# Loading a kernel's first operands in whole rows, with the indices handled first and the low part of x multiplied last

## The chip, the cores and the metric

The kernel runs on one core of a Trainium2 chip. The metric is the device time of one execution in microseconds (us). "KB" here is 1024 bytes, and the GB/s are the profile's own.

## What is computed

`x` has 8 sequences of 128 tokens with 512 features, so 1024 tokens in all. Two layers follow one another, each with a residual. The first is a gated MLP of width 1376 whose three weight matrices carry a low-rank adapter chosen per sequence by an index; the second is one linear layer with an adapter chosen by another index.

```python
def lora_add(base, inp, A, B):                       # per sequence b, adapter of index idx[b]
    t = einsum('bri,bni->bnr', A[idx], inp)          # rank 16
    return base + einsum('bor,bnr->bno', B[idx], t) * 0.5
gate = lora_add(x @ W_gate.T, x, A_gate, B_gate)     # 512 -> 1376
up   = lora_add(x @ W_up.T,   x, A_up,   B_up)
act  = silu(gate) * up
x    = x + lora_add(act @ W_down.T, act, A_down, B_down)
x    = x + x @ W.T + (x @ lora_A[label]) @ lora_B_w.T * 0.5
```

All inputs are float32. The first index array has values from 2 to 6 (out of 16 adapters), the second from 0 to 2 (out of 5). A negative index would count from the end, and the kernel keeps that: it adds the number of adapters to negative values and clamps.

## The kernel before

**Split products.** Every float32 operand is split into a high part, rounded to fp32r, and a low part, the rest. A product is then three TensorE passes: hi·hi, hi·lo and lo·hi. The high part is a cast, made by ScalarE (`nc.scalar.copy`, lines 536 and 539 at the start), the low part a subtraction `raw - hi` by VectorE (the helper `lo`, line 674). So each operand passes through a chain: its DMA, a cast by ScalarE, a subtraction by VectorE, then TensorE.

**Tiling.** x lies transposed in `x_full` as 4 chunks `k` of 128 features by 1024 tokens (512 KB each); its parts are `x_hi` and `x_lo` (both in the tensor that the profile calls `parts`). The 1376 rows of gate and up are 11 chunks `f` of 128 (one of them short, with 96 rows). One chunk's weights for both matrices are 128 x 1024 (512 KB) in `w_raw`, in columns ordered by (k, gate or up, 128); the parts are `w_hi` and `w_lo`. Chunk f = 0 is multiplied first: for each k and for gate and up, three passes over two halves of 512 tokens, so 12 matmuls for each k and 48 in all. Chunk k = 0 of it has its own loop (line 1095), which takes half 0 of the tokens and then half 1; k = 1 to 3 go through `gate_up_chunk` and `product` (line 959), which take hi·hi, hi·lo, lo·hi.

**After the first products.** The short chunk follows (f = 1, `short_chunk`, line 999), 96 matmuls of 256 columns. Its weights hold the adapters' A matrices in their last columns (`early_act` holds the hi and lo parts, lines 547 and 674), so it also makes the adapters' t. VectorE scales that (line 795), it is split again, and the adapter products (line 978) use it. Then come chunk f = 2, chunks 3 to 10 by a seven-product scheme over sums of x chunks (`mix`, line 693), the down projection and the last layer.

**Order.** Every engine runs its own hand-written list in order and waits on semaphores. SyncE (SP) issues all DMAs. At the head: for each k, a quarter of the first weights (128 x 256, rows of 1 KB), then that chunk of x, in two halves (rows of 2 KB) for k = 0 and 1 and whole (rows of 4 KB) for k = 2 and 3; the 16 indices behind the first half of x; then the short chunk's weights. SP then waits until VectorE has wrapped and clamped the indices (`wrap_indices`, lines 764 to 770), reads them into registers, and issues the gathers of the A matrices (line 339), `own`, the weights of f = 2 (line 301, once `w_lo` is done) and the gathers of the B matrices (line 306). ScalarE and VectorE follow the order of arrival: weights quarter, x chunk, next quarter, and so on; VectorE wraps the indices after chunk k = 0. TensorE runs 8 warm-up matmuls on constants (line 1084) before its first product.

Of the kernel before, what the change touches and what calls it, by code (L numbers as in the profile page):

```python
# [12 lines left out]
P = 128  # L13
SEQS = 8
TOK = SEQS * P
HALF = 512
HALVES = TOK // HALF
# [13 lines left out]
LORA_SCALE = 0.5  # L31
X_PIECES = HC + 2
PIECES = HC
PAIRS = (FC - 1) // 2
# [12 lines left out]
def gated_lora_mlp_then_lora_linear(nc, x_t, sequence_indices, own, w_gate_up, w_down, w_one, a_gate_up, a_down, a_one,  # L47
                                    b_gate_up, b_down, b_one, out_t):
    with ExitStack() as ctx:
# [3 lines left out]
        def sem(name):  # L53
            return ctx.enter_context(nc.semaphore(name))
# [62 lines left out]
        def plain(part, s):  # L117
            return part[:, (1 - s) * SLOT:(1 - s) * SLOT + 2 * H]
# [37 lines left out]

        x_loaded = [sem(f"x_loaded{i}") for i in range(X_PIECES)]
        w0_loaded = [sem(f"w0_loaded{k}") for k in range(HC)]
        w_loaded = [sem(f"w_loaded{s}") for s in range(2)]
# [95 lines left out]

        x_pieces = [[slice(0, HALF), slice(HALF, TOK)]] * 2 + [[slice(0, TOK)]] * (HC - 2)

# [15 lines left out]
        def first_banks(f):  # L273

            return psum[:, 2 * f:2 * f + 2, :], psum[:, 4 + 2 * f:6 + 2 * f, :]
# [17 lines left out]
        def _(sp):  # L293
# [29 lines left out]

            piece = 2 * H // PIECES
            i = 0
# [142 lines left out]
        def _(act):  # L468
            piece = 2 * H // PIECES

            def hi_of_b(f):
# [59 lines left out]
            nc.scalar.activation(silu_warm[:, :], warm[0:1, 0:1], ACT.Silu).then_inc(silu_table, 1)  # L531
            i = 0
            for k in range(HC):
                act.wait_ge(w0_loaded[k], 16)
                cols = slice(k * piece, (k + 1) * piece)
                nc.scalar.copy(plain(w_hi, 0)[:, cols], w_raw[:, 0, cols]).then_inc(w_hi_ready, 1)  # L536
                for tok in x_pieces[k]:
                    act.wait_ge(x_loaded[i], 16)
                    nc.scalar.copy(x_hi[:, k, tok], x_full[:, k, tok]).then_inc(x_hi_ready, 1)  # L539
                    i += 1  # L540
            for g in range(2):
# [128 lines left out]
        def _(dve):  # L670
            piece = 2 * H // PIECES
# [88 lines left out]
            def wrap_indices():  # L760
# [10 lines left out]
                last.then_inc(idx_step, 1)  # L771

            i = 0
            for k in range(HC):
                dve.wait_ge(w_hi_ready, k + 1)
                cols = slice(k * piece, (k + 1) * piece)
                lo(plain(w_lo, 0)[:, cols], w_raw[:, 0, cols], plain(w_hi, 0)[:, cols], w_lo_ready)
                for tok in x_pieces[k]:
                    dve.wait_ge(x_hi_ready, i + 1)
                    lo(x_lo[:, k, tok], x_full[:, k, tok], x_hi[:, k, tok], x_lo_ready)  # L780
                    i += 1
# [6 lines left out]
            dve.wait_ge(w_hi_ready, PIECES + 1)  # L788
            lo(plain(w_lo, 0), w_raw[:, 0, :], plain(w_hi, 0), w_lo_ready)

# [8 lines left out]


            mix(T1, mix_full(T3), mix_full(T1))
            mix(T3, mix_full(T2), mix_full(T3))
            lo_of_b(0)
            dve.wait_ge(own_loaded, 16)
# [148 lines left out]
        def _(pe):  # L953
# [131 lines left out]

            pe.wait_ge(w_hi_ready, 1)
            for n, tok in enumerate(x_pieces[0]):
# [31 lines left out]

            pe.wait_ge(w_hi_ready, PIECES + 1)  # L1120
            pe.wait_ge(w_lo_ready, PIECES + 1)
# [191 lines left out]
```

## Time and profile before

| | us |
|---|---|
| Median of 3 runs (lowest, highest) | 232.84 (232.83, 233.43) |
| The profiled execution, its own time | 232.69 |
| Its span, first to last instruction | 230.9 |
| TensorE busy | 224.1 (97% of the span) |
| VectorE, ScalarE busy | 157.7, 108.8 |
| First product of TensorE starts | 6.12 |
| TensorE runs without a gap from | 10.49 |

Between the span and the profiled execution's time lie 1.8 us of launch and end. The granted clock in the records is 1.00 throughout. Times in the views below are counted from the span's start. A view of "landing" counts from the start of a DMA's issue by SP to its completion.

### The profile page before, as it was taken

What the parts mean: (1) busy time and instruction counts of PE and PEld (TensorE: products, weight loads), DVE (VectorE), ACT (ScalarE), POOL (GpSimd) and SP (SyncE); (2) the same over time, 40 slices, a digit from 0 to 9 for tenths busy, and PEclk for the clock granted to TensorE, in tenths of its full rate; (3) what the DMA queues carried; (4) which work ended last, traced back from release to release, by engine and by line L of the source; (5) the groups of instructions that cost most, each with busy time, mean ns of one, the idle gap of its engine ahead of it and who ended that gap; (6) DMA issues with size and microseconds to landing.
All of it is one profiled execution on the core that took longest, in us unless ns stands there. A gap on an engine that the chain in (4) does not pass through costs nothing.

```text
span 230.9 us, 3247 instructions
## 1 busy us (share of the span) xinstructions
PE 224.1 (97%) x1105; PEld 186.9 (81%) x1105; DVE 157.7 (68%) x228; ACT 108.8 (47%) x165; POOL 2.6 (1%) x6
## 2 busy tenths in 40 slices
PE   6699999999999999999999999999999999999995
PEld 1579998877888888887888888888888988888884
DVE  0689999999897989898897684315229990230264
ACT  3585797575554746556664655123253250020320
POOL 1000000000000000000000000000000300000000
DMA  4985141024423223240204312593500100000027
GB/s 150 336 280 192 32 150 55 26 70 146 144 53 113 72 94 86 81 122 22 92 3 112 105 45 71 173 360 105 185 32 24 45 0 3 0 0 0 3 81 282
DMA packets 16304, 22.77 MB, mean 99 GB/s; under 512 B 2594, under 2 KB 10690, under 8 KB 16290
## 3 DMA queue, kind: packets, MB, share of 16 engines
q1 hardware_dynamic: 16290, 22.59, 30.2%
q8 instruction: 8, 0.13, 0.2%
q14 instruction: 6, 0.05, 0.1%
HBM read 20.48 MB, written 2.10 MB: 98 GB/s over the span
## 4 chain that ended last, share of the span: by engine, by line
PE 94%; DMA 2%; SPq 1%; DVE 1%; ACT 0%; issue 0%
PE psum L959 39%; PE psum L1010 34%; PE psum L999 5%; PE psum L1178 4%; PE psum L1023 4%; PE psum L1199 2%; PE psum L1247 2%; DMA full<-x_t 2%; PE psum L969 2%; PE psum L978 1%; PE psum L1262 1%; DVE parts L674 1%; SPq L327 0%; SPq L330 0%; ACT parts L539 0%
## 5 line engine op out<-in xcount | busy, mean ns | idle before, releaser
L1010 PE MATMUL psum<-parts,w_hi 128*128 128x512 f32 x224 | 70.0, 393 | 0.0
L959 PE MATMUL psum<-parts,w_hi 128*128 128x512 f32 x176 | 47.4, 391 | 1.4 <-DVE parts L674 1.4
L1010 PEld LDWEIGHTS psum<-parts,w_hi 128*128 128x128 f32 x224 | 39.9, 189 | 7.3 <-issue 0.4
L1010 PE MATMUL psum<-parts,w_lo 128*128 128x512 f32 x112 | 43.7, 390 | 0.0
L959 PEld LDWEIGHTS psum<-parts,w_hi 128*128 128x128 f32 x176 | 32.6, 188 | 8.5 <-ACT w_hi L536 1.8
L674 DVE TENSOR_TENSOR w_lo<-w_raw,w_hi 128x256 fp32r<-128x256 f32 (+4 forms) x45 | 22.0, 508 | 25.1 <-ACT w_hi L611 21.1
L959 PE MATMUL psum<-parts,w_lo 128*128 128x512 f32 x88 | 27.1, 389 | 0.0
L1010 PEld LDWEIGHTS psum<-parts,w_lo 128*128 128x128 f32 x112 | 21.0, 188 | 4.6
L674 DVE TENSOR_TENSOR parts<-full,parts 128x1024 fp32r<-128x1024 f32 (+1 forms) x18 | 19.7, 1103 | 6.7 <-ACT parts L539 3.7
L959 PE MATMUL psum<-early_act,w_hi 128*128 128x512 f32 x88 | 23.7, 391 | 0.0
L743 DVE TENSOR_TENSOR full<-psum,full 128x512 f32<-128x512 f32 x24 | 16.5, 687 | 5.7 <-ACT full L512 3.3
L959 PEld LDWEIGHTS psum<-parts,w_lo 128*128 128x128 f32 x88 | 16.5, 188 | 3.5
L959 PEld LDWEIGHTS psum<-early_act,w_hi 128*128 128x128 f32 x88 | 16.2, 188 | 3.3 <-issue 0.2
L611 ACT CAST w_hi<-w_raw 128x384 fp32r<-128x384 f32 x10 | 5.1, 514 | 25.9 <-PE psum L959 25.9
L1023 PEld LDWEIGHTS psum<-t_both,b_stacks 96*128 96x128 f32 x64 | 11.6, 189 | 3.3 <-DVE b_stacks L674 1.1
L674 DVE TENSOR_TENSOR b_stacks<-b_raw,b_stacks 32x1024 fp32r<-32x1024 f32 x11 | 13.3, 1216 | 1.4 <-ACT b_stacks L477 1.3
L959 PE MATMUL psum<-early_act,w_lo 128*128 128x512 f32 x44 | 13.6, 389 | 0.0
L477 ACT CAST b_stacks<-b_raw 96x1024 fp32r<-96x1024 f32 x11 | 11.4, 1050 | 3.5 <-DMA b_raw<-b_gate_up 2.6
L1023 PE MATMUL psum<-t_both,b_stacks 96*128 96x256 f32 x64 | 13.0, 287 | 0.0
L999 PE MATMUL psum<-parts,early_act 128*128 128x256 f32 x96 | 11.8, 283 | 0.0
L999 PEld LDWEIGHTS psum<-parts,early_act 128*128 128x128 f32 x96 | 11.7, 192 | 0.1
L928 DVE TENSOR_TENSOR full<-psum,full 128x1024 f32<-128x1024 f32 x4 | 4.8, 1220 | 10.0 <-PE psum L1199 9.9
(105 smaller groups left out, 284.1 us busy)
## 6 DMA issues: line engine op xcount, KB each, us to landing
w_raw<-w_gate_up SPq DMA_DIRECT2D x10, 512.0 KB, 3.4
b_raw<-b_gate_up SPq DMA_DIRECT2D x72, 48.0 KB, 2.0
full<-x_t SPq DMA_DIRECT2D x6, 512.0 KB, 7.2
w_raw<-w_down SPq DMA_DIRECT2D x11, 256.0 KB, 2.8
out_t<-full SPq DMA_DIRECT2D x7, 256.0 KB, 2.3
full<-x_t SPq DMA_DIRECT2D x4, 256.0 KB, 4.8
w_raw<-w_one SPq DMA_DIRECT2D x4, 256.0 KB, 2.8
b_raw<-b_gate_up SPq DMA_DIRECT2D x8, 96.0 KB, 2.4
```

Source lines behind the costliest of these rows:

```text
L477: nc.scalar.copy(b_stack[:, slot, :], b_raw[0:STACK, slot, :]).then_inc(b_hi_ready, 1)
L611: nc.scalar.copy(ring_hi[slot][:, 0:H - P], raw[:, 0:H - P]).then_inc(down_hi_ready, 1)
L674: nc.vector.tensor_tensor(out, raw, hi.bitcast(F32), ALU.subtract).then_inc(ready, 1)
L743: return nc.vector.tensor_tensor(out, bank, out, ALU.add).then_inc(ready, 1)
L928: nc.vector.tensor_tensor(x_full[:, c, :], at, x_full[:, c, :], ALU.add).then_inc(x1_ready, 1)
L959: mm = nc.tensor.matmul(out[:, n, :], w, v[:, n, :], start=first and w is w_h and v is v_h, stop=False)
L969: mm = nc.tensor.matmul(t_banks[:, n, j * PAIR:(j + 1) * PAIR], a, v[:, n, j * PAIR:(j + 1) * PAIR], start=k == 0 and j == 0 and v is x1_h ...
L999: mm = nc.tensor.matmul(out, w[:, k, g, q, :], v[:, k, tok], start=k == 0 and j == 0 and w is short_hi and v is x_hi, stop=k == HC - 1 and ...
L1010: mm = nc.tensor.matmul(out, w, v[k], start=first and k == 0 and w is w_h and v is v_hi, stop=closes and k == 1 and w is w_l, skip_group_c ...
L1023: mm = nc.tensor.matmul(out[:, j * PAIR:(j + 1) * PAIR], b_stack[:, s, (2 * q + g) * P:(2 * q + g + 1) * P], t_stacks[g][:, q * PAIR:(q + ...
L1178: mm = nc.tensor.matmul(t_banks[:, n, :], a, v[0:rows, n, :], start=first and v is act_hi[f], stop=last and v is act_lo[f])
L1199: mm = nc.tensor.matmul(banks(c)[:, n, j * PAIR:(j + 1) * PAIR], w[:, q, c * P:(c + 1) * P], v[:, n, j * PAIR:(j + 1) * PAIR], start=False ...
```

## The change

SP's list at the head becomes: x chunk 0 whole (rows of 4 KB), the first 256 columns of the weights, the indices, the other 768 columns in one DMA (rows of 3 KB), then x chunks 1 to 3 whole, then the short chunk's weights. That is 8 DMAs where there were 12, with the same bytes.

VectorE wraps the indices first of all. It then also rounds the first 256 weight columns itself (a new `tensor_copy`), which ScalarE did before; ScalarE starts with x chunk 0 (cast in two halves as before), then casts the 768 columns, then x chunks 1 to 3. x chunk 1 is now cast and subtracted in one piece of 1024 instead of two of 512.

TensorE multiplies k = 1 to 3 in the order w_hi·x_hi, w_lo·x_hi, w_hi·x_lo, each over gate and up and both halves, with a wait ahead of each pass instead of all waits ahead of the chunk. Further down VectorE's list, two `mix` operations change places with the low part of f = 2's weights. SP waits for `w_lo_ready` 2 instead of 4 ahead of loading f = 2.

```diff
@@ sync @@
-            for k in range(HC):
-                sp.dma_start(w_raw[:, 0, k * piece:(k + 1) * piece],
-                             w_gate_up[0, :, k * piece:(k + 1) * piece]).then_inc(w0_loaded[k], 16)
-                for tok in x_pieces[k]:
-                    sp.dma_start(x_full[:, k, tok], x_t[k * P:(k + 1) * P, tok]).then_inc(x_loaded[i], 16)
-                    if i == 0:
-                        sp.dma_start(idx_raw[:, :, :].rearrange("p t b -> p (t b)"), sequence_indices).then_inc(idx_loaded, 16)
-                    i += 1
+            load_x(0)
+            load_first_w(0)
+            sp.dma_start(idx_raw[:, :, :].rearrange("p t b -> p (t b)"), sequence_indices).then_inc(idx_loaded, 16)
+            load_first_w(1)
+            for k in range(1, HC):
+                load_x(k)
@@ scalar @@
             for k in range(HC):
-                act.wait_ge(w0_loaded[k], 16)
-                cols = slice(k * piece, (k + 1) * piece)
-                nc.scalar.copy(plain(w_hi, 0)[:, cols], w_raw[:, 0, cols]).then_inc(w_hi_ready, 1)
+                if k == 1:
+                    act.wait_ge(w0_loaded[1], 16)
+                    cols = w0_pieces[1]
+                    nc.scalar.copy(plain(w_hi, 0)[:, cols], w_raw[:, 0, cols]).then_inc(w_hi_ready, 1)
@@ vector @@
+            wrap_indices()
+            cols = w0_pieces[0]
+            dve.wait_ge(w0_loaded[0], 16)
+            nc.vector.tensor_copy(plain(w_hi, 0)[:, cols], w_raw[:, 0, cols]).then_inc(w0_hi_ready, 1)
+            dve.wait_ge(w0_hi_ready, 1)
+            lo(plain(w_lo, 0)[:, cols], w_raw[:, 0, cols], plain(w_hi, 0)[:, cols], w_lo_ready)
...
-                if k == 0:
-                    wrap_indices()
@@ tensor @@
-                pe.wait_ge(w_hi_ready, k + 1)
-                pe.wait_ge(w_lo_ready, k + 1)
-                pe.wait_ge(x_hi_ready, X_PIECES - HC + k + 1)
-                pe.wait_ge(x_lo_ready, X_PIECES - HC + k + 1)
-                for g, out in enumerate(first_banks(0)):
-                    mm = gate_up_chunk(k, 0, g, out)
+                pe.wait_ge(w_hi_ready, 1)
+                pe.wait_ge(x_hi_ready, k + 2)
+                for w, v in ((w_hi, x_hi), (w_lo, x_hi), (w_hi, x_lo)):
+                    if w is w_lo:
+                        pe.wait_ge(w_lo_ready, PIECES)
+                    if v is x_lo:
+                        pe.wait_ge(x_lo_ready, k + 2)
```

SP, the DMAs at the head, before:

```order
L327 DMA w_raw<-w_gate_up 128x256
L330 DMA full<-x_t 128x512
L332 DMA idx_raw<-sequence_indices 1x16
L330 DMA full<-x_t 128x512
L327 DMA w_raw<-w_gate_up 128x256
L330 DMA full<-x_t 128x512 x2
L327 DMA w_raw<-w_gate_up 128x256
L330 DMA full<-x_t 128x1024
L327 DMA w_raw<-w_gate_up 128x256
L330 DMA full<-x_t 128x1024
L334 DMA w_raw<-w_gate_up 128x1024
```

The same place of SP after the change:

```order
L326 DMA full<-x_t 128x1024
L329 DMA w_raw<-w_gate_up 128x256
L333 DMA idx_raw<-sequence_indices 1x16
L329 DMA w_raw<-w_gate_up 128x768
L326 DMA full<-x_t 128x1024 x3
L337 DMA w_raw<-w_gate_up 128x1024
```

The indices stay third in the queue, with 640 KB ahead of them instead of 384 KB; x chunk 1 now has 1024 KB ahead of it.

VectorE (DVE), the head of its list before, where each `w_lo` and `parts` is the low part of a piece of weights or of x:

```order
L674 TENSOR_TENSOR w_lo<-w_raw,w_hi 128x256
L674 TENSOR_TENSOR parts<-full,parts 128x512 x2
L764 TENSOR_SCALAR idx_wrap<-idx_raw 1x8 x2
L767 ISA idx_sum<-idx_raw,idx_wrap 1x32
L770 TENSOR_SCALAR idx<-idx_sum 1x8 x2
L674 TENSOR_TENSOR w_lo<-w_raw,w_hi 128x256
L674 TENSOR_TENSOR parts<-full,parts 128x512 x2
L674 TENSOR_TENSOR w_lo<-w_raw,w_hi 128x256
L674 TENSOR_TENSOR parts<-full,parts 128x1024
```

The head of VectorE's list after:

```order
L762 TENSOR_SCALAR idx_wrap<-idx_raw 1x8 x2
L765 ISA idx_sum<-idx_raw,idx_wrap 1x32
L768 TENSOR_SCALAR idx<-idx_sum 1x8 x2
L774 CAST w_hi<-w_raw 128x256
L672 TENSOR_TENSOR w_lo<-w_raw,w_hi 128x256
L672 TENSOR_TENSOR parts<-full,parts 128x512 x2
L672 TENSOR_TENSOR w_lo<-w_raw,w_hi 128x768
L672 TENSOR_TENSOR parts<-full,parts 128x1024 x3
```

The five index operations moved to the front, a cast of the first weights is new behind them, and the low parts of the other weights are one piece ahead of x chunk 1.

TensorE (PE), where chunk k = 1 begins, before:

```order
L959 MATMUL psum<-parts,w_hi 128x512 [waits x_hi_ready,x_lo_ready,w_lo_ready,w_hi_ready]
L959 MATMUL psum<-parts,w_hi 128x512 x3
L959 MATMUL psum<-parts,w_lo 128x512 x2
L959 MATMUL psum<-parts,w_hi 128x512 x4
L959 MATMUL psum<-parts,w_lo 128x512 x2
```

The same place after:

```order
L1112 MATMUL psum<-parts,w_hi 128x512 [waits x_hi_ready,w_hi_ready]
L1112 MATMUL psum<-parts,w_hi 128x512 x3
```

The first four matmuls of the chunk no longer wait for the low part of x.

## Rows read from the trace of the kernel before

**Rows 1.** The page: busy time by engine, and shares of the last chain.
```profile
PE 224.1 (97%) x1105; PEld 186.9 (81%) x1105; DVE 157.7 (68%) x228; ACT 108.8 (47%) x165; POOL 2.6 (1%) x6
...
PE 94%; DMA 2%; SPq 1%; DVE 1%; ACT 0%; issue 0%
```

**Rows 2.** The chain that ended last, in order: start us, us, what.
```profile
8.39 0.63 ACT parts L539
...
9.05 1.31 DVE parts L674 x2
...
10.49 8.54 PE psum L959 x36
19.04 10.07 PE psum L999 x84
```

**Rows 3.** Timeline, TensorE and indices: start us, us, engine line op [idle before <-releaser].
```profile
1.32 3.48 PE L1084 MATMUL psum<-warm 128*128 128x512 bf16 x8 [1.32 <-POOL warm L410]
...
6.12 0.70 PE L1095 MATMUL psum<-parts,w_hi 128*128 128x512 f32 x2 [1.31 <-ACT parts L539]
...
7.27 0.23 DVE L764 TENSOR_SCALAR idx_wrap<-idx_raw 1x8 int32<-1x8 int32 x2
...
7.72 0.23 DVE L770 TENSOR_SCALAR idx<-idx_sum 1x8 int32<-1x8 int32 x2
...
8.49 0.61 PE L1095 MATMUL psum<-parts,w_hi 128*128 128x512 f32 x2
```

**Rows 4.** Timeline: SP's first issue, and casts of ScalarE that waited for a transfer.
```profile
0.74 0.39 SPq L327 DMA_DIRECT2D w_raw<-w_gate_up  x1
...
10.87 1.05 ACT L539 CAST parts<-full 128x1024 fp32r<-128x1024 f32 x1 [0.94 <-DMA full<-x_t]
...
13.88 1.48 ACT L547 CAST early_act<-w_raw 128x1536 fp32r<-128x1536 f32 x1 [0.32 <-DMA w_raw<-w_gate_up]
```

**Rows 5.** DMA issues at 2.03 and at 13.54: count, KB, us to landing.
```profile
full<-x_t SPq DMA_DIRECT2D x1, 256.0 KB, 4.0
...
w_raw<-w_gate_up SPq DMA_DIRECT2D x1, 512.0 KB, 3.3
```

**Rows 6.** A later burst: its issues, then landings of those at 147.0, 147.4, 147.9.
```profile
146.48 0.90 SPq L322 DMA_DIRECT2D w_raw<-w_one  x2
147.43 1.97 SPq L388 DMA_DIRECT2D full<-x_t  x4
...
w_raw<-w_one SPq DMA_DIRECT2D x1, 256.0 KB, 4.0
...
full<-x_t SPq DMA_DIRECT2D x1, 512.0 KB, 6.3
...
full<-x_t SPq DMA_DIRECT2D x1, 512.0 KB, 7.1
```

**Rows 7.** Instructions of single lines: ns min/median/max, first and last start.
```profile
L539 ACT CAST parts<-full x6: 617/621/1054, 5.4 to 12.5; 128x512 fp32r<-128x512 f32 x4, 128x1024 fp32r<-128x1024 f32 x2
L674 DVE TENSOR_TENSOR w_lo<-w_raw,w_hi x5: 419/424/1221, 3.6 to 20.2; 128x256 fp32r<-128x256 f32 x4, 128x1024 fp32r<-128x1024 f32 x1
```

**Rows 8.** Timeline, 14 to 34 us: the first and last links of the adapters' chain.
```profile
15.39 1.76 DVE L674 TENSOR_TENSOR early_act<-w_raw,early_act 128x1536 fp32r<-128x1536 f32 x1 [0.57 <-ACT early_act L547]
...
27.44 1.22 DVE L674 TENSOR_TENSOR t_both<-sums,t_both 32x1024 fp32r<-32x1024 f32 x1
...
28.95 1.12 PE L978 MATMUL psum<-t_both,b_stacks 96*128 96x256 f32 x8
```

**Rows 9.** Windows: stretch, us, PE PEld DVE ACT POOL busy, clock, DMA share, GB/s.
```profile
5.00:6.00 1.00, 0.00 (x0) 0.00 (x0) 0.00 (x0) 0.62 (x1) 0.00 (x0) 1.00 0.64 204
...
13.00:14.00 1.00, 1.00 (x6) 0.69 (x5) 0.92 (x3) 0.69 (x2) 0.00 (x0) 1.00 0.98 286
...
15.00:16.00 1.00, 1.00 (x6) 0.82 (x5) 0.60 (x1) 0.69 (x3) 0.00 (x0) 1.00 1.01 389
...
150.00:151.00 1.00, 1.00 (x6) 0.83 (x5) 0.00 (x0) 0.00 (x0) 0.00 (x0) 1.00 0.88 272
```

More of the change, by code:

```diff
@@ L31 @@
 LORA_SCALE = 0.5
-X_PIECES = HC + 2
-PIECES = HC
+PIECES = 2
 PAIRS = (FC - 1) // 2
@@ L155, in gated_lora_mlp_then_lora_linear @@
         t_one = b_raw[0:GROUP, 0, :]
-        x_loaded = [sem(f"x_loaded{i}") for i in range(X_PIECES)]
-        w0_loaded = [sem(f"w0_loaded{k}") for k in range(HC)]
+        x_loaded = [sem(f"x_loaded{i}") for i in range(HC)]
+        w0_loaded = [sem(f"w0_loaded{k}") for k in range(PIECES)]
+        w0_hi_ready = sem("w0_hi_ready")
         w_loaded = [sem(f"w_loaded{s}") for s in range(2)]
@@ L254, in gated_lora_mlp_then_lora_linear @@
         engines = ctx.enter_context(nc.Block())
-        x_pieces = [[slice(0, HALF), slice(HALF, TOK)]] * 2 + [[slice(0, TOK)]] * (HC - 2)
+        w0_pieces = [slice(0, 2 * P), slice(2 * P, 2 * H)]
+        x_pieces = [[slice(0, HALF), slice(HALF, TOK)]] + [[slice(0, TOK)]] * (HC - 1)
         out_pieces = [(o, slice(n * HALF, (n + 1) * HALF)) for o in range(HC) for n in range(HALVES)]
@@ L322, in load_one, with load_x, load_first_w @@
                 sp.dma_start(one_raw[k], w_one[k * P:(k + 1) * P, :]).then_inc(one_loaded[k], 16)
-            piece = 2 * H // PIECES
-            i = 0
-            for k in range(HC):
-                sp.dma_start(w_raw[:, 0, k * piece:(k + 1) * piece],
-                             w_gate_up[0, :, k * piece:(k + 1) * piece]).then_inc(w0_loaded[k], 16)
-                for tok in x_pieces[k]:
-                    sp.dma_start(x_full[:, k, tok], x_t[k * P:(k + 1) * P, tok]).then_inc(x_loaded[i], 16)
-                    if i == 0:
-                        sp.dma_start(idx_raw[:, :, :].rearrange("p t b -> p (t b)"), sequence_indices).then_inc(idx_loaded, 16)
-                    i += 1
+            def load_x(k):
+                sp.dma_start(x_full[:, k, :], x_t[k * P:(k + 1) * P, :]).then_inc(x_loaded[k], 16)
+            def load_first_w(i):
+                sp.dma_start(w_raw[:, 0, w0_pieces[i]], w_gate_up[0, :, w0_pieces[i]]).then_inc(w0_loaded[i], 16)
+            load_x(0)
[4 more added lines that the diff above has]
+                load_x(k)
             sp.dma_start(w_raw[:, 1, :], w_gate_up[1, :, :]).then_inc(short_loaded, 16)
@@ L468, in _ @@
         def _(act):
-            piece = 2 * H // PIECES
             def hi_of_b(f):
@@ L670, in _ @@
         def _(dve):
-            piece = 2 * H // PIECES
             def lo(out, raw, hi, ready):
@@ L771, in wrap_indices @@
                 last.then_inc(idx_step, 1)
+            wrap_indices()
[4 more added lines that the diff above has]
+            lo(plain(w_lo, 0)[:, cols], w_raw[:, 0, cols], plain(w_hi, 0)[:, cols], w_lo_ready)
             i = 0
             for k in range(HC):
-                dve.wait_ge(w_hi_ready, k + 1)
-                cols = slice(k * piece, (k + 1) * piece)
-                lo(plain(w_lo, 0)[:, cols], w_raw[:, 0, cols], plain(w_hi, 0)[:, cols], w_lo_ready)
+                if k == 1:
+                    cols = w0_pieces[1]
+                    dve.wait_ge(w_hi_ready, 1)
+                    lo(plain(w_lo, 0)[:, cols], w_raw[:, 0, cols], plain(w_hi, 0)[:, cols], w_lo_ready)
                 for tok in x_pieces[k]:
-                    dve.wait_ge(x_hi_ready, i + 1)
+                    i += 1
+                    dve.wait_ge(x_hi_ready, i)
                     lo(x_lo[:, k, tok], x_full[:, k, tok], x_hi[:, k, tok], x_lo_ready)
-                    i += 1
-                if k == 0:
-                    wrap_indices()
             for g in range(2):
@@ L798, in t_of_short @@
                 lo_of_t(g, t_stacks[g], t_full)
+            dve.wait_ge(x_lo_ready, HC + 1)
             mix(T1, mix_full(T3), mix_full(T1))
             mix(T3, mix_full(T2), mix_full(T3))
+            dve.wait_ge(w_hi_ready, 2)
+            lo(plain(w_lo, 0), w_raw[:, 0, :], plain(w_hi, 0), w_lo_ready)
             lo_of_b(0)
@@ L1084, in _ @@
                 nc.tensor.matmul(psum[:, 7, :], warm[:, 0:P], warm[:, :], start=True, stop=True)
-            pe.wait_ge(w_hi_ready, 1)
+            pe.wait_ge(w0_hi_ready, 1)
             for n, tok in enumerate(x_pieces[0]):
@@ L1097, in _ @@
             for k in range(1, HC):
-                pe.wait_ge(w_hi_ready, k + 1)
-                pe.wait_ge(w_lo_ready, k + 1)
-                pe.wait_ge(x_hi_ready, X_PIECES - HC + k + 1)
-                pe.wait_ge(x_lo_ready, X_PIECES - HC + k + 1)
-                for g, out in enumerate(first_banks(0)):
-                    mm = gate_up_chunk(k, 0, g, out)
+                pe.wait_ge(w_hi_ready, 1)
[5 more added lines that the diff above has]
+                        pe.wait_ge(x_lo_ready, k + 2)
+                    for g, out in enumerate(first_banks(0)):
+                        cols = slice((2 * k + g) * P, (2 * k + g + 1) * P)
+                        for n in range(HALVES):
+                            mm = nc.tensor.matmul(out[:, n, :], plain(w, 0)[:, cols], v[:, k, n * HALF:(n + 1) * HALF],
+                                                  start=False, stop=False)
             mm.then_inc(first_products_done, 1)
@@ L1118, in _ @@
                 mm.then_inc(t_done, 1)
-            pe.wait_ge(w_hi_ready, PIECES + 1)
+            pe.wait_ge(w_hi_ready, 2)
             pe.wait_ge(w_lo_ready, PIECES + 1)
```

6 lines of the change are left out of this document (1 added, 5 removed).

## The prediction, made before the changed kernel was run

> **What bounds the kernel now.** I read the page first: TensorE is busy 97% of the span and makes 94% of the chain that ended last [rows 1]. So only what moves TensorE's work, or the start of it, counts. The chain in order of time [rows 2] shows where that start is: from 10.49 us on, TensorE's groups follow one another to the end without a gap; ahead of it stand the DMA of x chunk 1 (landed by 8.39), a cast and two subtractions. The head is therefore the only place where this change can win or lose, and a microsecond there is a microsecond of the total, as long as the operands of the next stages come early enough too.
>
> The timeline [rows 3] shows the head from TensorE's side. The warm-ups end at 4.80. The first product waits for the cast of x and starts at 6.12; its 12 matmuls for k = 0 end at 9.10 (8.49 + 0.61). Then TensorE idles until 10.49, since k = 1 waits for its last low part, which VectorE ends at 10.36 (9.05 + 1.31 [rows 2]). The 36 matmuls of k = 1 to 3 take 8.54 to 19.04. One matmul of 512 columns costs about 0.228 (groups of two last 0.61 with their modelled end, but 12 such in a row advance by 2.74; 36 would take 8.2, and 0.3 of the 8.54 is a small wait ahead of k = 2). I keep 8.2 as the lower price and 8.54 as the upper.
>
> Last the transfers. The casts of ScalarE that waited give landing times: 1024 KB had landed by 8.39 [rows 2], 1920 KB by 10.87 and all 3072 KB by 13.88 [rows 4]. The second x half, issued at 2.03 with 4.0 to landing [rows 5], made 640 KB at 6.03.
>
> **The change, part by part.** The sum is made of three gates, of which the latest sets the time at which TensorE runs through; after it come the 36 matmuls. Before, TensorE reached the short chunk (line 999) at 19.04.
>
> *Landing times.* This is the unknown of the change. The bytes are the same, so whole rows can only help by speed. What needs to land: 640 KB (x chunk 0, first weights) for the first product, 1536 KB (with the rest of the weights and x chunk 1) for k = 1, 3072 KB for the short chunk.
> - By the landing curve of the run before, 640 KB come at 6.03, 1536 KB at about 9.8 (between 1024 KB at 8.39 and 1920 KB at 10.87), 3072 KB at 13.88.
> - The other end: a 512 KB load in whole 4 KB rows alone took 3.3 to landing [rows 5], and the stretch from 10.87 to 13.88 landed 1152 KB, 1.3 us per 512 KB. That gives x chunk 0 at 0.74 + 3.3 = 4.0, 640 KB at 4.4, 1536 KB at 6.7, 3072 KB at 10.6.
> - Between them lies the nearest row in kind, a burst with four x chunks in 4 KB rows behind one another [rows 6]. Its first issue is at 146.48; 512 KB had landed at 151.0 (147.0 + 4.0), 1024 KB at 153.7 (147.4 + 6.3), 1536 KB at 155.0 (147.9 + 7.1), so 4.5, 7.2 and 8.5 after the first issue. From a first issue at 0.74 [rows 4] that gives x chunk 0 at 5.2, 1024 KB at 8.0, 1536 KB at 9.3, and by 1.3 per 512 KB 3072 KB at about 13.1; 640 KB, a quarter of the way from 512 to 1024, at 5.9.
>
> I take the burst. Its slow first stretch is also that of the head: the windows show 204 GB/s at 5 to 6 us with the queues busy 0.64, and 272 GB/s at 0.88 in the burst, against 389 GB/s for the lone load [rows 9]. Whole rows seem to fill the queues better, but what lands last lags in both.
>
> The Trainium skill's page "DMA: Bandwidth & Descriptors" (Specifications) speaks against this part: it puts the smallest transfer that runs at line rate at 512 B, so that rows of 1 and 2 KB would already be as fast as rows of 4 KB. The trace disagrees at that size: while the gathers' 512 B rows ran, the queues were full at 286 GB/s, against 389 with 4 KB rows [rows 9]. For 1 and 2 KB rows this is open; if the page holds for them, the landing curve stays, which is the second rival below.
>
> *First gate, the start of k = 0.* The weights' cast moves to VectorE, behind the index operations. These last 0.68 (7.27 to 7.95 [rows 3]) and now stand on the path, since the indices are third in the queue and land about with the first weights. The cast by VectorE has no row. A subtraction of the same 128 x 256 took 0.42 [rows 7] and is the upper end; half a streaming part is the lower, since 0.42 for 256 and 1.22 for 1024 columns leave a fixed 0.15 and thus 0.29. I take 0.35, nearer to a kind of operation that certainly exists here. So TensorE starts at 5.9 + 0.68 + 0.35 + 0.05 = 7.0, which is 0.9 later than before: the weights' quarter used to be ready first, now it is last. With the 2.98 that the 12 matmuls took, k = 0 is over at 10.0. The ends: 5.5 and 8.5 for the fast curve.
>
> The Trainium skill's page "VectorE: DVE Perf Modes" (What auto-detection actually checks) says that a one-source operation whose operands are both in SBUF runs at two elements per cycle even in fp32. By it the cast would be at the lower end, 0.29, and the start 0.06 earlier; no run here has yet shown such a cast.
>
> *Second gate, the start of k = 1.* It waits for x chunk 1's high part only: landing plus a cast of 1024 columns, 1.05 [rows 7]. 9.3 + 1.05 + 0.05 = 10.4. The weights are ready by then: 1024 KB at 8.0, a ScalarE cast of 768 columns at 0.84 (between 0.40 for 256 and 1.05 for 1024), and a subtraction of 0.95, over at 9.8. The low part of x is needed only 8 matmuls later, at 12.2; VectorE has it at 10.4 + 1.23 = 11.6. Moving it last thus takes 1.3 off the wait for this chunk, and the 1536 KB instead of 1024 KB that must land take 0.9 back. k = 2 and 3 land 1.3 apart while TensorE needs 2.74 for each, so nothing waits there: 36 matmuls at 0.228 are 8.2.
>
> *Sum.* TensorE reaches the short chunk at 10.4 + 8.2 = 18.6 instead of 19.04: 0.4 less.
>
> *Third gate, the stages behind.* The short chunk is the next to be late. In the run before its weights landed at 13.88, VectorE began on them at 15.39 and worked without a gap until the low part of t was ready at 28.66, and TensorE took it at 28.95 [rows 8]. With 0.3 to 0.45 of slack, TensorE cannot reach the short chunk sooner than 3.2 after VectorE begins on it. At 13.1 + 1.5 for the cast that is 14.6 + 3.2 = 17.8, under 18.6: no cost. The indices are ready sooner (6.6 instead of 7.95), and with them SP's gathers of A, the load of f = 2 and the gathers of B. The two swapped `mix` operations cost nothing: the same three operations end at the same time, and f = 2 is multiplied from 31 us on. From there each stage moves with TensorE. So 232.69 - 0.4 = 232.3. The profiled execution lies 0.15 below the median of 232.84.
>
> **Rivals.**
> 1. *The head loses its slow stretch* (fast curve). For it: the queues were busy only 0.64 of 5 to 6 us [rows 9] while DMAs waited, and there are now 8 with fewer packets. Against: the burst had whole rows and was slow for 5 us. Start at 5.5, k = 0 over at 8.5, x chunk 1 ready at 7.8: 8.5 + 8.2 = 16.7, a gain of 2.3, 230.4. Half of the way, 231.2, is likelier than all of it.
> 2. *The landing curve stays*. Per byte the burst landed hardly sooner than the head: 1024 KB at 7.2 after its first issue, against 7.65 (8.39 - 0.74) in the head. Then k = 1 starts at 9.8 + 1.1 = 10.9 and the short chunk at 19.1: 232.7, no change.
> 3. *Slower: the indices hold VectorE.* VectorE's first instruction now waits for the 64 bytes of indices, and all its work stands behind: the cast, without which TensorE can't start, and every low part. In the run before they were used at 7.27 without a wait, with 384 KB ahead of them; that is all the trace says, and now 640 KB are ahead. TensorE would start 1.1 after they land, and reach the short chunk 2.98 + 8.2 later. It loses if they land after 6.8. At 7.7 the short chunk is reached at 20.0, 0.9 late: 233.6. An idle TensorE could also lose its clock: the 8 warm-ups took 3.48, 0.43 each, which is 512 columns at 1.2 GHz, the first products 0.23, at 2.4 GHz. The idle time before the first product grows from 1.3 to 2.2 in my forecast and to 4.0 here; k = 0 at the lower level would cost 12 x 0.2 = 2.4 more.
> 4. *The change does not do what it says*: if the first product, 0.9 later, were the last gate, the low part moved last would bring nothing. At 7.0 + 2.98 it is 0.4 under the second gate; a start 0.4 later ties them. This lies within the range.
>
> **The numbers.** A measurement of this kernel tells about 0.3% from no change, which is 0.7 us, so faster means under 232.14. My forecast (burst curve, 231.7 to 232.7) gets 0.45, of which 0.19 lies under that line and 0.26 above; rival 1 0.24, faster; rival 2 0.14, the same; rival 3 0.17, slower. Faster 0.43, same 0.40, slower 0.17. The range goes from half of rival 1 and a little more, 230.9, to where rival 3 begins to bite with a spread like the 0.6 of the runs shown, 233.4.
>
> **What would show it.** Right: the first product near 7.0 behind VectorE's cast; the DMA of x chunk 1 as the releaser ahead of ScalarE's cast near 9.3; k = 1 from 10.4 on hi·hi before the low part exists; the short chunk at 18.6. Rival 1 shows as x chunk 0 landing before 4.7 and DMA shares near 1.0 from 3 us on; rival 2 as x chunk 1 landing near 9.8; rival 3 as a long wait of VectorE's index operation for its DMA. The prediction is wrong if the short chunk's operands release line 1003, or if a gap appears ahead of line 982, as the third gate has little slack.

## The result, and the profile after

The changed kernel took 231.21 us in the median of 22 runs (230.56 to 232.62), the kernel before 232.62 in as many runs beside it (232.15 to 233.43). The ratio is 0.9945, with a 95% interval of 0.9932 to 0.9957: faster by 0.55%, clear of no change. The profiled execution took 231.20 (span 229.4), 1.49 less than the one before. 232.3 had been forecast, with a range of 230.9 to 233.4, and the time lies inside that range. The size of the gain was missed: 0.4 was forecast, three to four times that was found.

The page after: busy times, and the shares of the last chain [rows 1].

```profile
PE 224.0 (98%) x1105; PEld 187.0 (81%) x1105; DVE 157.6 (69%) x226; ACT 107.7 (47%) x161; POOL 2.6 (1%) x6
...
PE 96%; DMA 2%; DVE 0%; SPq 0%; issue 0%
```

TensorE does the same work. The chain in order of time says where the 1.49 went [rows 2] (start us, us, what):

```profile
1.19 4.34 DMA w_raw<-w_gate_up
...
5.56 0.30 DVE w_hi L774
...
5.91 3.17 PE psum L1099 x12
9.08 0.05 issue
9.13 8.43 PE psum L1112 x36
17.55 10.07 PE psum L1003 x84
27.63 0.96 PE psum L982 x8
```

The short chunk (line 1003) is reached at 17.55 instead of 19.04, which is the 1.49 of the total. The chain now runs back through the first 256 weight columns and VectorE's cast; k = 0 ends at 9.08 and k = 1 starts at 9.13, where there was a hole of 1.4. The timeline of the head has the other gates [rows 3, 4] (start us, us, engine line op, idle before and what ended it):

```profile
4.09 1.14 ACT L540 CAST parts<-full 128x512 fp32r<-128x512 f32 x2 [1.85 <-DMA full<-x_t]
4.34 0.23 DVE L762 TENSOR_SCALAR idx_wrap<-idx_raw 1x8 int32<-1x8 int32 x2 [4.34 <-DMA idx_raw<-sequence_indices]
...
5.56 0.29 DVE L774 CAST w_hi<-w_raw 128x256 fp32r<-128x256 f32 x1 [0.52 <-DMA w_raw<-w_gate_up]
...
7.93 1.05 ACT L540 CAST parts<-full 128x1024 fp32r<-128x1024 f32 x1 [0.51 <-DMA full<-x_t]
...
9.02 3.80 DVE L672 TENSOR_TENSOR parts<-full,parts 128x1024 fp32r<-128x1024 f32 x3 [0.61 <-ACT parts L540]
...
11.92 1.48 ACT L547 CAST early_act<-w_raw 128x1536 fp32r<-128x1536 f32 x1 [0.36 <-DMA w_raw<-w_gate_up]
```

x chunk 0 landed at 4.1, the indices at 4.3, the first weights at 5.5, x chunk 1 at 7.9 and the short chunk's weights at 11.9. x chunk 0 had been put at 5.2, the last two at 9.3 and 13.1. The low part of x chunk 1 exists only at 10.25, so k = 1 did start 1.1 ahead of it.

The windows show where the transfers are faster [rows 9] (stretch, us, PE PEld DVE ACT POOL busy, clock, DMA share, GB/s):

```profile
3.00:4.00 1.00, 1.00 (x4) 0.44 (x3) 0.00 (x0) 0.00 (x0) 0.00 (x0) 1.00 0.67 247
4.00:5.00 1.00, 0.57 (x3) 0.01 (x1) 0.59 (x5) 0.91 (x2) 0.00 (x0) 1.00 0.57 214
5.00:6.00 1.00, 0.09 (x1) 0.10 (x1) 0.44 (x3) 0.23 (x1) 0.00 (x0) 1.00 0.91 362
6.00:7.00 1.00, 1.00 (x5) 0.54 (x5) 1.00 (x3) 0.42 (x1) 0.00 (x0) 1.00 1.01 411
```

At 5 to 6 us the queues move 362 GB/s where they moved 204. At 3 to 5 us they are still slow, 247 and 214 GB/s with 0.67 and 0.57 busy.

### The profile page after: what moved, and what is told of

The parts are those of the page before. It is cut to its first block, busy times and chain, and to the rows that moved or that the text cites. A ratio compares the mean times of both kernels' runs of the same rounds, so it can differ in the third digit from the quotient of the medians.

```text
span 229.4 us, 3234 instructions
## 1 busy us (share of the span) xinstructions
PE 224.0 (98%) x1105; PEld 187.0 (81%) x1105; DVE 157.6 (69%) x226; ACT 107.7 (47%) x161; POOL 2.6 (1%) x6
## 4 chain that ended last, share of the span: by engine, by line
PE 96%; DMA 2%; DVE 0%; SPq 0%; issue 0%
PE psum L963 36%; PE psum L1014 34%; PE psum L1003 5%; PE psum L1188 4%; PE psum L1112 4%; PE psum L1027 4%; PE psum L1209 3%; PE psum L1257 2%; DMA w_raw<-w_gate_up 2%; PE psum L973 2%; PE psum L1099 1%; PE psum L982 1%; PE psum L1272 1%; DVE full L954 0%; SPq L326 0%; DVE w_hi L774 0%
## 5 line engine op out<-in xcount | busy, mean ns | idle before, releaser
L1014 PE MATMUL psum<-parts,w_hi 128*128 128x512 f32 x224 | 70.0, 394 | 0.0
L1014 PEld LDWEIGHTS psum<-parts,w_hi 128*128 128x128 f32 x224 | 40.0, 189 | 7.3 <-issue 0.4
L1014 PE MATMUL psum<-parts,w_lo 128*128 128x512 f32 x112 | 43.7, 390 | 0.0
L963 PE MATMUL psum<-parts,w_hi 128*128 128x512 f32 x152 | 40.7, 390 | 0.0
L672 DVE TENSOR_TENSOR w_lo<-w_raw,w_hi 128x512 fp32r<-128x512 f32 (+5 forms) x43 | 21.7, 525 | 21.3 <-ACT w_hi L611 21.1
L963 PEld LDWEIGHTS psum<-parts,w_hi 128*128 128x128 f32 x152 | 28.3, 188 | 5.7
L1014 PEld LDWEIGHTS psum<-parts,w_lo 128*128 128x128 f32 x112 | 21.1, 188 | 4.6
L963 PE MATMUL psum<-parts,w_lo 128*128 128x512 f32 x76 | 23.4, 390 | 0.0
L963 PEld LDWEIGHTS psum<-parts,w_lo 128*128 128x128 f32 x76 | 14.3, 188 | 3.0
```

The source lines that it names most:

```text
L963: mm = nc.tensor.matmul(out[:, n, :], w, v[:, n, :], start=first and w is w_h and v is v_h, stop=False)
L1014: mm = nc.tensor.matmul(out, w, v[k], start=first and k == 0 and w is w_h and v is v_hi, stop=closes and k == 1 and w is w_l, skip_group_c ...
```

## The experiments

Twelve kernels, the changed one among them, ran on three chips, in sets of four. The texts ahead of them speak of theories: A is the one of gates and landing times that explains the gain, C is the one of TensorE's clock. Each ratio is to the kernel before on the same chip.

### Undoing one part at a time

**Narrow rows.** The order of the transfers is kept, their pieces are those of before.

```diff
-                sp.dma_start(x_full[:, k, :], x_t[k * P:(k + 1) * P, :]).then_inc(x_loaded[k], 16)
+                for tok in x_rows[k]:            # two halves for k = 0 and 1
+                    sp.dma_start(x_full[:, k, tok], x_t[k * P:(k + 1) * P, tok]).then_inc(x_loaded[k], 16)
```

(and the 768 weight columns as three DMAs of 256)

> The changed kernel with its order of transfers kept, but in the pieces of the kernel before: x chunks 0 and 1 in halves (rows of 2 KB), the weights in quarters (rows of 1 KB). Theory A, the gain comes from whole rows landing sooner (1536 KB at 7.9 us instead of about 9.8): here x chunk 1 lands at 9.3 or later, TensorE begins k = 1 at 10.4 or later, and the time is that of the kernel before within 0.5 us, ratio 0.998 to 1.002. Theory B, the order of the engines' work brings the gain and the row width nothing: x chunk 1 lands near 8, k = 1 starts near 9.2, ratio 0.994 to 0.995.

233.06, ratio 1.0003 (0.9965 to 1.0041): the whole gain is gone. But its profile shows three differences at once. ScalarE's cast of x chunk 1 waited for its DMA until 9.32 instead of 7.93, as theory A has it. The indices landed at 5.45 instead of 4.34, so their handling stood ahead of the first product, which started at 6.40 instead of 5.91. And TensorE's clock fell in k = 0. The timeline of this kernel, then its windows (PE PEld DVE ACT POOL, clock, DMA share, GB/s):

```profile
5.45 0.23 DVE L766 TENSOR_SCALAR idx_wrap<-idx_raw 1x8 int32<-1x8 int32 x2 [5.45 <-DMA idx_raw<-sequence_indices]
...
7.46 1.99 PE L1103 MATMUL psum<-parts,w_hi 128*128 128x512 f32 x4
9.25 1.05 PE L1103 MATMUL psum<-parts,w_lo 128*128 128x512 f32 x2
9.32 1.04 ACT L544 CAST parts<-full 128x1024 fp32r<-128x1024 f32 x1 [2.19 <-DMA full<-x_t]
...
6.00:7.00 1.00, 0.60 (x3) 0.44 (x4) 0.97 (x5) 0.71 (x1) 0.00 (x0) 1.00 0.69 191
...
8.00:9.00 1.00, 1.00 (x4) 0.80 (x3) 0.88 (x2) 0.00 (x0) 0.00 (x0) 0.50 1.03 332
```

The granted clock is 0.50, which is 1.2 GHz, from about 7.6 to 11; TensorE had been idle from 4.6 to 6.4 and had then run its first four products at nearly full pace (the next group starts 1.06 later). The four matmuls from 7.46 advance by 0.45 each (the next group starts at 9.25) instead of 0.23, and k = 0 ends at 11.1. The third set tries to separate clock and landing. Four of the 12 runs have a low stretch in their record, by their mean clock of about 0.993 (this one, at 233.09, and three from 234.92 to 235.15). The other eight have a median of 232.46, against 232.70 for the runs of the kernel before that have none.

**All waits ahead of each chunk.** TensorE's order for k = 1 to 3 as before.

```diff
+                pe.wait_ge(w_lo_ready, PIECES)
+                pe.wait_ge(x_lo_ready, k + 2)
+                for g, out in enumerate(first_banks(0)):
+                    mm = gate_up_chunk(k, 0, g, out)
```

> The changed kernel with TensorE's order of k = 1 to 3 as before (hi*hi, hi*lo, lo*hi, all four waits ahead of each chunk). In the changed kernel's profile VectorE has the low part of x chunk 1 at 10.25 us and TensorE starts k = 1 at 9.13. Theory A (the gates of the prediction): k = 1 starts at 10.3, the short chunk is reached 1.1 to 1.2 later, ratio to before 0.999 to 1.0. Rival: some of the lost time was slack, since the stages behind TensorE had little room; then less than 0.6 is lost, ratio below 0.997.

232.21, ratio 0.9972 (0.9951 to 0.9993), so about half of the gain is left by the medians. Its chain:

```profile
9.02 1.05 ACT parts L540
10.07 0.09 issue
10.16 8.43 PE psum L963 x36
18.59 10.07 PE psum L1003 x84
```

x chunk 1 landed at 7.71 and its low part was ready at 10.0, so k = 1 started at 10.16, 1.0 later than in the changed kernel's profile and 1.2 later than it could have (high part at 8.76, k = 0 over at 8.9). In the profile that is theory A's size; the ratio lies between theory and rival. Its runs also spread less (231.97 to 233.17) than those of the changed kernel, which would fit if a late k = 0 hides behind this wait; no run shows that by itself.

**ScalarE casts the first weights, ahead of x.**

```diff
+            act.wait_ge(w0_loaded[0], 16)
+            nc.scalar.copy(plain(w_hi, 0)[:, first], w_raw[:, 0, first]).then_inc(w0_hi_ready, 1)
             for k in range(HC):
```

> The changed kernel with the first 256 weight columns cast by ScalarE ahead of x chunk 0, as before. The weights land at 5.5 us there, so ScalarE holds x chunk 0 (landed 4.1) until 5.5 + 0.4 and the first product starts at 6.6 instead of 5.9. Theory A: the start of k = 0 is the gate next to that of k = 1 (9.08 against 9.0 in the profile), so all of the 0.65 is lost: ratio 0.997 to 0.998. Rival: the start of k = 0 has slack against x chunk 1 and less than 0.2 is lost, ratio 0.994 to 0.995.

232.79, ratio 0.9982 (0.9954 to 1.0010). The median comes close to theory A, the profile doesn't: the first product started at 6.17, not at 6.6, since the weights had landed at 5.1, but the first four took twice their time, and k = 0 lasted until 10.57. From its timeline and its chain:

```profile
6.17 1.19 PE L1100 MATMUL psum<-parts,w_hi 128*128 128x512 f32 x2 [1.25 <-ACT parts L543]
7.16 1.05 PE L1100 MATMUL psum<-parts,w_lo 128*128 128x512 f32 x2
...
6.17 4.40 PE psum L1100 x12
10.57 8.18 PE psum L1113 x36
18.75 10.07 PE psum L1004 x84
```

4.40 for the 12 matmuls against 3.17 is 1.2 of clock, more than the late start. Here the record of the granted clock says 1.00 all the time; the matmuls' own spacing (7.16 to 8.01 for two, 0.43 each, as in the warm-ups) is the evidence. So the run doesn't tell what the cast's place costs by itself.

**Indices wrapped behind chunk k = 0.**

```diff
-            wrap_indices()
             cols = w0_pieces[0]
...
+                if k == 0:
+                    wrap_indices()
```

> The changed kernel with the index operations behind the low parts of chunk k = 0 again. TensorE's first gates don't move (in the changed kernel the indices were wrapped at 5.0, before the first weights had landed at 5.5). SP's gathers start 2.5 us later and the A matrices land near 16 instead of 13.7. Theory A (third gate): VectorE's chain from the short chunk to the low part of t gets a hole of 1 to 1.4 and TensorE waits ahead of the adapters for 0.5 to 1.0: ratio 0.997 to 0.999. Rival: the stages behind have room, nothing changes: ratio 0.994 to 0.995.

232.57, ratio 0.9978 (0.9955 to 1.0002): theory A. The profile shows the third gate biting, not at the A matrices, as I had it (they landed at 14.2), but at the B matrices. Timeline, 19 to 31 us:

```profile
22.07 2.00 ACT L478 CAST b_stacks<-b_raw 96x1024 fp32r<-96x1024 f32 x2 [3.73 <-DMA b_raw<-b_gate_up]
...
24.40 1.23 DVE L797 SCALAR_TENSOR_TENSOR sums<-psum,own_sb 32x1024 f32<-32x1024 f32 x1
...
28.22 1.19 PE L983 MATMUL psum<-t_both,b_stacks 96*128 96x256 f32 x8 [0.90 <-ACT t_both L484]
```

SP's gathers came 2.5 later, ScalarE waited 3.73 for the B matrices, VectorE reached t (line 797) at 24.40, about 1.3 after TensorE had finished t (48 matmuls of 0.122 behind 17.24), and TensorE waited 0.90 ahead of the adapters. This kernel had reached the short chunk sooner than the changed one (17.24). Of the 1.8 won there over the kernel before (19.04), 1.2 was given back 10 us later; the indices at the head are what lets the whole of it count.

### The loads alone, and the clock

**The changed kernel again,** as anchor.

> The changed kernel itself, as the anchor of this chip. In the first set the 12 matmuls of k = 0 took 3.1 us in one profile and 4.2 in another (0.43 each, the lower clock level) although the rest of the head was alike. Theory C (clock): the clock rises at some time between the warm-ups and the end of k = 0, and the changed kernel, which has no slack between k = 0 and k = 1, pays for a late rise: runs near 231.0 and runs near 232.5, ratio 0.993 to 0.996. Rival: the spread comes from the landing of the transfers, and a profile with a late k = 1 shows its products at 0.23 each.

231.94, ratio 0.9951 (0.9921 to 0.9981). Five of its 12 runs lie between 232.6 and 232.9, four between 231.09 and 231.20 and one at 230.43, which is the profiled one: x chunk 1 landed at 7.29, k = 1 started at 8.55.

**Three more warm-ups** (`WARM_UP = 11`).

> The changed kernel with 11 warm-up matmuls instead of 8, so that TensorE is busy up to about 6.0 us, past the cast of the first weights (5.4 to 5.9). Theory C: the clock is up when k = 0 begins in more of the runs; the first product starts 0.1 to 0.6 later, which costs less than it saves: runs above 232 become rare, median 230.8 to 231.2, ratio 0.992 to 0.994. Rival (landing theory): the spread stays and the later start costs 0.2 to 0.5, ratio 0.996 or more.

231.27, ratio 0.9919 (0.9891 to 0.9946), 11 runs from 230.64 to 231.98. With the repeat in the third set that is 23 runs, none above 232.0, against 10 of 34 of the changed kernel. That is what theory C forecast. It doesn't show the clock as the cause, as no profile of the changed kernel with 8 warm-ups caught a slow k = 0 (both profiles have 3.17) and the record reads 1.00 in its late runs. Whether the mean gains is not shown either: the repeat's ratio is no better than the changed kernel's. Its profile also shows the other source of spread, a late landing: x chunk 1 came at 8.74, k = 1 started at 9.93 and the run took 231.91, with all products at full pace.

**The same on the kernel before.**

> The kernel before with 11 warm-up matmuls instead of 8. There TensorE idled 1.4 us between k = 0 and k = 1 (9.10 to 10.49), so a slow k = 0 was partly hidden. Theory C: the warm-ups bring at most 0.3 us, ratio 0.998 to 1.0. Rival: the clock costs both kernels the same, then the gain is that of the pair above, 0.3% or more.

233.42, ratio 1.0011 (0.9981 to 1.0040): nothing gained, as theory C has it. But the profile doesn't tell why. Its head was 0.13 sooner than before (short chunk at 18.91); then the B matrices landed at 23.15 instead of 21.81, and TensorE waited 0.32 ahead of the adapters.

**The DMAs alone.** The kernel before with the new list of transfers:

```diff
+            load_x(0)
+            sp.dma_start(w_raw[:, 0, 0:2 * P], w_gate_up[0, :, 0:2 * P]).then_inc(w0_loaded[0], 16)
...
-                act.wait_ge(w0_loaded[k], 16)
+                act.wait_ge(w0_loaded[min(k, 1)], 16)
```

> The kernel before with the changed kernel's DMAs alone (whole rows, their order); casts, subtractions and index operations in the old order. Gates by the durations of the profiles: ScalarE casts the first weights at 5.5, the first product starts at 6.5; VectorE wraps the indices at 7.9, has the low parts of x chunk 1 at 10.4, and TensorE starts k = 1 at 10.5, as before. Theory A: the sooner landing alone brings nothing, ratio 0.998 to 1.001, and the gain needs the reordering of VectorE and TensorE. Rival: whole rows carry the gain, ratio 0.996 or less.

232.65, ratio 0.9981 (0.9956 to 1.0007), not told from no change. Its profile:

```profile
5.47 0.40 ACT L535 CAST w_hi<-w_raw 128x256 fp32r<-128x256 f32 x1 [3.23 <-DMA w_raw<-w_gate_up]
...
7.71 1.14 ACT L538 CAST parts<-full 128x512 fp32r<-128x512 f32 x2 [0.49 <-DMA full<-x_t]
...
6.54 4.77 PE psum L1094 x12
11.31 8.16 PE psum L958 x36
```

x chunk 1 landed at 7.7, as in the changed kernel, but ScalarE had stood 3.23 on the first weights with x chunk 0 long there, the first product started at 6.54, and k = 0 took 4.77 at the lower clock. Without that the low parts of x chunk 1, ready at 9.85, would have been the gate, half a microsecond under the 10.49 of before. So faster loads alone bring at most a third of the gain by this profile. The new order alone, with the old pieces, shows no gain either (1.0003 above, 1.0012 below). The full gain needs both.

### Row width against the number of DMAs, with 11 warm-ups

**The anchor,** 11 warm-ups.

> The changed kernel with 11 warm-ups once more, as the anchor of this chip, so that the three others are compared without the clock's luck. All theories: 0.992 to 0.994, no run above 232.2.

231.63, ratio 0.9951 (0.9933 to 0.9969), runs from 231.15 to 231.97: no late run, as expected, but less gain than the 0.992 to 0.994 expected. x chunk 1 landed at 8.31.

**Narrow rows with 11 warm-ups** (the edit of the first experiment).

> As the anchor, but x chunks 0 and 1 in halves of 512 tokens (rows of 2 KB) and the weights in quarters (rows of 1 KB). Without warm-ups to 6 us this lost the whole gain, but with k = 0 at the lower clock level. Theory A: x chunk 1 lands at 9.3 instead of 7.5 to 8.7, k = 1 starts 0.6 to 1.5 later than in the anchor: ratio 0.995 to 0.998. Theory C alone (the clock made the loss): ratio within 0.001 of the anchor's.

232.64, ratio 1.0012 (0.9977 to 1.0048). The profiled run, at 232.17 one of the faster ones, has all products but the first two at full pace and x chunk 1 at 8.83, so k = 1 started at 10.02, 0.5 after the anchor's. x chunk 0 landed at 4.19, as with whole rows (4.14): what narrow pieces cost came behind it. They cost 0.6 in that pair of profiles and 1.0 in the medians; the expected range was missed on the slow side. Part of the 1.0 is clock, since the warm-ups did not hold it: three runs above 234.5 have the low stretch in their record (0.993). The other nine have a median of 232.28, 0.65 above the anchor.

Such low stretches follow the pieces. On the three chips 21 of 101 runs of the kernel before have one, and 10 of 36 of the three other kernels with narrow pieces; of the 126 runs with whole rows or 64-row loads, those of the result included, none has. Why is open.

**Whole rows, but x chunks 0 and 1 in two DMAs of 64 rows each.**

```diff
+                for row in x_rows[k]:            # 0:64 and 64:128 for k = 0 and 1
+                    sp.dma_start(x_full[row, k, :], x_t[k * P + row.start:k * P + row.stop, :]).then_inc(x_loaded[k], 16)
```

> As the anchor, but x chunks 0 and 1 each come as two DMAs of 64 whole rows (4 KB) instead of one of 128: two more DMAs, the same row width. Theory A (row width): x chunk 1 lands as in the anchor, within 0.3 us; ratio within 0.001 of the anchor's. Rival (the number of DMAs, thus the time at which x chunk 1 is issued, decides): x chunk 1 lands as late as in the next kernel, and the ratio is that kernel's.

233.08, ratio 1.0013 (0.9996 to 1.0031). Theory A falls in the form in which I had written it: the rows are as wide as in the anchor and the gain is gone all the same. The timeline and two windows of this kernel:

```profile
0.74 1.22 SPq L328 DMA_DIRECT2D full<-x_t  x2
...
5.61 1.14 ACT L542 CAST parts<-full 128x512 fp32r<-128x512 f32 x2 [3.37 <-DMA full<-x_t]
...
9.34 1.05 ACT L542 CAST parts<-full 128x1024 fp32r<-128x1024 f32 x1 [1.17 <-DMA full<-x_t]
...
2.00:3.00 1.00, 1.00 (x3) 1.00 0.85 164
...
7.00:8.00 1.00, 1.00 (x5) 1.00 1.02 234
```

x chunk 0 landed at 5.6, 1.5 later than whole, and x chunk 1 at 9.3. The queues are full (share 1.02) at 234 GB/s, where the changed kernel moves 401 at 7 to 8 us, and each of the two half loads takes SP 0.6 to issue instead of 0.39. So two loads of 64 partitions are slower than one of 128, and this run can't serve to separate row width from the number of DMAs. That stays open. In these profiles one DMA of 128 whole rows lands x chunk 1 soonest of the three forms (8.31, against 8.83 and 9.34), though whole loads alone already spread from 7.3 to 8.7. The Trainium skill has this as a rule: "DMA: Bandwidth & Descriptors" (Rules for kernel authors) advises one transfer of 128 partitions over two of disjoint halves, since these serialize. The trace agrees that one transfer is better: the two halves cost 0.6% of the kernel. Whether it is because they serialize, no run here tells.

**A new order, meant to beat both.** First weights ahead of x chunk 0 and cast before the indices are wrapped, the next 256 columns ahead of x chunk 1, the last 512 behind it; 10 warm-ups.

```diff
-        w0_pieces = [slice(0, 2 * P), slice(2 * P, 2 * H)]
+        w0_pieces = [slice(0, 2 * P), slice(2 * P, 4 * P), slice(4 * P, 2 * H)]
-            load_x(0)
             load_first_w(0)
+            load_x(0)
```

> A version meant to beat both: the first 256 weight columns are issued ahead of x chunk 0 and cast before the indices are wrapped, the next 256 come right ahead of x chunk 1, the last 512 behind it; 10 warm-ups. By the gates: weights at 3.1, x chunk 0 at 4.5, first product at 5.2 to 5.6 instead of 5.4 to 5.9; x chunk 1 has 256 KB less ahead of it, k = 1 at 8.4. The short chunk's operands (second and third gate near 16.3) leave room for 0.3 to 0.6 over the anchor: ratio 0.990 to 0.992. Rival: the slow first stretch of the transfers is one of time, x chunk 0 behind the weights lands at 5.3 or later, and the start is no sooner: ratio as the anchor's or 0.002 worse.

231.47, ratio 0.9942 (0.9919 to 0.9965), runs from 231.31 to 231.88: as the anchor's, where 0.990 to 0.992 was expected. The weights landed at 3.18, but x chunk 0 behind them only at 5.03, so the first product started at 5.79, later than the anchor's 5.45. x chunk 1 landed at 7.63, which made k = 1 sooner; the next gate took that back. Its chain:

```profile
5.79 2.97 PE psum L1100 x12
...
8.83 8.44 PE psum L1113 x36
17.27 10.07 PE psum L1004 x84
27.34 0.35 issue
27.69 1.19 PE psum L983 x8
```

It reached the short chunk at 17.27, 0.67 ahead of the anchor, and took 231.49 against 231.55: it waited 0.35 ahead of the adapters. The short chunk's weights landed at 12.8, behind the last weights and x chunks, VectorE began on them at 14.34, and its list ran without a hole up to t. The prediction's third gate, the short chunk no sooner than 3.2 behind VectorE's start, gives 17.54 and thus a wait of 0.27.

### One number for all of them

Time of the profiled execution minus the start of the short chunk, by the chains:

| kernel | short chunk at | time | difference |
|---|---|---|---|
| before | 19.04 | 232.69 | 213.65 |
| changed | 17.55 | 231.20 | 213.65 |
| changed, again | 16.91 | 230.43 | 213.52 |
| all waits ahead | 18.59 | 232.18 | 213.59 |
| ScalarE casts first weights | 18.75 | 232.37 | 213.62 |
| 11 warm-ups | 18.34 | 231.91 | 213.57 |
| 11 warm-ups, again | 17.94 | 231.55 | 213.61 |
| 64-row loads | 18.94 | 232.53 | 213.59 |
| narrow rows, 11 warm-ups | 18.47 | 232.17 | 213.70 |
| narrow rows | 19.35 | 233.09 | 213.74 |
| loads alone | 19.47 | 233.05 | 213.58 |
| new order | 17.27 | 231.49 | 214.22 |
| before, 11 warm-ups | 18.91 | 233.12 | 214.21 |
| indices wrapped late | 17.24 | 232.03 | 214.79 |

Eleven profiles, over a range of 2.7 us, agree within 0.22: the head is paid one for one. The last three are those in which TensorE waited ahead of the adapters (0.35, 0.32 and 0.90); each also shows 1.19 instead of 0.96 for the eight adapter products behind the wait.

## Why the prediction was right, and where it was not

**That the head alone counts** was right while no wait stands behind it, and is shown by the table.

**Landing times: the step that failed.** I took the burst behind the MLP as the nearest row and put x chunk 1 at 9.3; it landed at 7.9 (7.3 to 8.7 over the profiles with whole loads). x chunk 0 was put at 5.2 and came at 4.1, the time of the lone 512 KB load that I had set as the other end. This term made most of the miss: with 7.9 in its place the second gate stands at 9.0, the short chunk at 17.2, and the gain would be 1.8. The row had been ill chosen: the first 512 KB of that burst were no x chunk but two loads of 256 KB, 128 rows of 2 KB, and its 4.5 for them did not carry over. The first rival, the fast curve, was nearer, but by half: x chunk 0 landed before 4.7 as it says, while the DMA share was 0.67 and 0.57 at 3 to 5 us instead of near 1.0. Its halfway value of 231.2 is the measured median, and that is luck, as no working led to the half. The range held because it was wide enough for this rival.

**The 36 matmuls and k = 0.** 8.2 was kept as the lower price, with 0.3 of the 8.54 taken off as a wait ahead of k = 2. The changed kernel took 8.43 without such a wait, so only 0.1 of it was one. With 8.43 the forecast itself would have been a gain of 0.2. The 12 matmuls of k = 0 took 3.17 instead of 2.98. These two terms are what lies between 1.8 and the measured 1.49.

**First gate.** 7.0 was forecast, 5.91 measured. 0.4 of it is the landing of the weights (5.5 for 5.9). 0.7 is the index operations, which I had put on the path behind weights and indices that land together; the indices landed at 4.3, over a microsecond ahead of the weights that were issued before them, and were wrapped by 5.0. The cast took 0.29 where I took 0.35, which is the lower end. By the Trainium skill's page "VectorE: DVE Perf Modes" (What auto-detection actually checks) a one-source operation with source and destination in SBUF runs in the 2x mode. The trace agrees: 0.27 to 0.29 in the ten profiles that have this cast on VectorE, against 0.42 for the subtraction of the same size. In two other profiles (all waits ahead, and 11 warm-ups again) the weights had landed by the time the index operations were over, so there these did stand on the path.

**Second gate.** Its form was right: the high part of x alone released k = 1 in the profiles with 11 warm-ups (whole, narrow and 64-row loads). In the changed kernel it stands next to the end of k = 0, 8.98 against 9.08, so the two gates that rival 4 wanted apart by 0.4 are tied, and either being late shows in the time.

**Third gate.** It was no cost in the changed kernel, as forecast (VectorE was idle for 0.53 ahead of t), and the late indices, the new order and the kernel before with 11 warm-ups show how near it is. I had tied it to the short chunk's weights alone; SP's gathers of B stand in it as well.

**Rival 3, the slow side,** did not come by the indices in the changed kernel; with narrow rows it did in part (indices at 5.45). Its second half, the clock, came by itself in three profiles of other kernels: products of k = 0 ran at 1.2 GHz, which cost 1.2 to 1.6 us against 3.17, where 2.4 had been put for all 12. It had been priced and given no weight of its own. That it also makes the late runs of the changed kernel (232.4 to 232.9) is likely, as they lie about 1.5 above the fast ones and are absent with 11 warm-ups, but no profile shows it.

**The second rival** was that the landing curve stays, as it would if rows of 1 and 2 KB ran as fast as rows of 4 KB. The Trainium skill's page "DMA: Bandwidth & Descriptors" (Specifications) puts the smallest transfer at line rate at 512 B. The curve did not stay: whole loads landed 1.9 ahead of it (7.9 against 9.8), and narrow pieces in the same order gave much of that back (8.8 to 9.3). That does not refute the 512 B, since fewer DMAs may have done it; which property of the pieces matters stays open.

## What to carry to other kernels

Where one engine runs without a gap to the end, find the instruction that starts the run and price everything ahead of it as a set of gates; move a gate only with the one tied to it, and look for the next gate some 10 us on, because index-dependent gathers late in SP's list can take the gain back. Load each chunk of the first operands with one DMA of 128 whole rows, and try that ahead of halves of its columns or partitions: it landed soonest here. If TensorE stands idle between the warm-ups and the first product, try warm-ups until the operands are there: here it did not surely move the median, but it took away the late runs of the changed kernel. It did not do so with narrow pieces.

## What the runs showed of the hardware that I had not expected

- Two DMAs of 64 partitions were much slower than one of 128 with the same rows: 234 GB/s with full queues against 401, and 5.6 against 4.1 for the first 512 KB.
- The 64 bytes of indices landed at 4.2 to 4.5 in six profiles, ahead of the 128 KB of weights issued before them, which landed at 4.9 to 5.5.
- TensorE's first 12 matmuls took 2.97 to 3.18 in eight profiles, 3.3 to 3.5 in three where the first pair was slow, and 4.4 to 4.8 in three (narrow rows, ScalarE's cast, loads alone). In these three TensorE had been idle for 1.79, 1.25 and 1.62; behind 1.31 and 1.34 of idle time, in the kernel before and the changed one, it ran at nearly full pace, so the length of the idle time alone does not sort them. The record of the granted clock showed the low level once (0.50); twice it said 1.00 while matmuls of 512 columns were spaced 0.43, as it also does during the warm-ups.
- A stretch of low granted clock shows in the record of 31 of 137 runs with narrow pieces at the head and of none of 126 runs without them.
